# Fourteen one-hot sums of a sorting pass, dealt over five units in threes instead of over seven in twos

### What is the reference?

```python
def spmm(h):
    return jax.ops.segment_sum(adj_val[:, None] * h[adj_col], adj_row, num_segments=N)
h = E
acc = E
for _ in range(LAYERS):            # 2
    h = _l2norm(spmm(h))
    acc = acc + h
graph_item_embs = acc / (LAYERS + 1)
...
select = W_K * _l2norm(sess_emb)
scores = select @ _l2norm(graph_item_embs).T
```

### Which lines change?

The table that says in which unit of a period each piece of the sort is done is written anew. The ninths are done in units 11 to 15, three in a unit (two in unit 15), where they were done in units 10 to 16, two in a unit. The copy of the halves moves from unit 16 to 15, the fold and the sum of the bad flags from 17 to 16, and the decoding with its transposition from 18 to 17. The slots stay in unit 10 and the placing in unit 19. The number and the shape of the instructions stay the same.

```diff
-        SORT = {"columns": None, "hot": (None, 1, 2), "order": 4, "pairs": 4, "codes": 5, "ranks": (6, 8, 9), "slots": 10, "bad": 17,
-                "ninths": {10: (0, 1), 11: (2, 3), 12: (4, 5), 13: (6, 7), 14: (8, 9), 15: (10, 11), 16: (12, 13)}, "copy": 16, "fold": 17, "decode": 18, "place": 19}
+        SORT = {"columns": None, "hot": (None, 1, 2), "order": 4, "pairs": 4, "codes": 5, "ranks": (6, 8, 9), "slots": 10, "bad": 16,
+                "ninths": {11: (0, 1, 2), 12: (3, 4, 5), 13: (6, 7, 8), 14: (9, 10, 11), 15: (12, 13)}, "copy": 15, "fold": 16, "decode": 17, "place": 19}
```

### Where does the old version spend its time?

The page is one execution under the profiler, slowest core; times in us unless marked ns, Lnnn a source line. Parts: engine busy times, 40 slices in busy tenths (PEclk is TensorE's granted clock), DMA queues, the critical chain, the costliest instruction groups (busy, mean ns, idle before and its releaser), DMA issues.

```text
span 2868.5 us, 93784 instructions
## 1 busy us (share of the span) xinstructions
PE 2489.0 (87%) x34877; PEld 2046.2 (71%) x34878; DVE 2019.0 (70%) x6234; ACT 1768.4 (62%) x4447; POOL 1932.9 (67%) x1940
## 2 busy tenths in 40 slices
PE   3888888998888888988599999999999999668888
PEld 2777777787777777777388888788888888524444
DVE  6788888778787788874367777777866676524554
ACT  1566666666666666667166666666666666434554
POOL 6777776666666666664677777777777777377640
PEclk9999999999999999999599999999999999856999
DMA  7422212112121121211522222222222222222334
GB/s 144 65 52 52 54 50 53 47 48 51 49 52 43 49 52 48 53 47 37 148 54 70 69 64 67 61 69 69 69 61 68 62 68 62 50 53 54 133 123 179
DMA packets 177953, 193.51 MB, mean 67 GB/s; under 512 B 97374, under 2 KB 136248, under 8 KB 177496
## 3 DMA queue, kind: packets, MB, share of 16 engines
q0 software_dynamic: 61824, 126.67, 18.0%
q1 hardware_dynamic: 115672, 60.75, 7.7%
HBM read 148.77 MB, written 38.51 MB: 65 GB/s over the span
## 4 chain that ended last, share of the span: by engine, by line
PE 40%; POOL 30%; issue 14%; DVE 8%; ACT 6%; SPq 1%; DMA 0%; DVEq 0%; POOLq 0%; ACTq 0%
POOL arena L648 30%; PE py L759 9%; PE win L771 6%; PE win L738 5%; PE pt L802 4%; PE py L771 3%; ACT stages L1075 2%; PE pm L748 2%; PE py L958 2%; PE pt L949 2%; DVE arena L1402 2%; DVE temps L1476 1%; ACT arena L1063 1%; DVE stages L1433 1%; PE win L967 1%
## 5 line engine op out<-in xcount | busy, mean ns | idle before, releaser
L648 POOL DMA_INDIRECT arena<-in_L_rec_E,idx_ring x849 | 887.5, 1045 | 409.3 <-issue 242.9
L648 POOL DMA_INDIRECT arena<-h_scratch,idx_ring x849 | 814.7, 960 | 301.0 <-issue 258.4
L759 PE MATMUL py<-gnat,arena 128*32 128x128 f32 x20400 | 717.6, 279 | 67.1 <-ACT stages L1075 43.7
L1063 ACT ACTIVATE arena<-pm,stages 128x512 f16<-128x512 f32 (+1 forms) x714 | 458.6, 642 | 319.3 <-PE pm L748 313.1
L759 PEld LDWEIGHTS py<-gnat,arena 128*32 128x32 f32 x20400 | 527.2, 111 | 151.0 <-issue 82.0
L1429 DVE TENSOR_SCALAR stages<-arena,stages 128x128 f32<-128x128 f32 x1275 | 362.8, 363 | 231.5 <-PE win L771 114.9
L771 PE MATMUL win<-stages 128*128 128x128 f32 x3400 | 511.6, 292 | 1.1 <-DVE stages L1429 0.8
L1082 ACT ACTIVATE arena<-arena,stages 128x512 f32<-128x512 f16 (+1 forms) x714 | 483.5, 677 | 22.2
L771 PEld LDWEIGHTS win<-stages 128*128 128x128 f32 x3400 | 420.6, 193 | 97.9 <-issue 96.9
L1402 DVE TENSOR_SCALAR arena<-arena 128x128 f32<-128x128 f32 x1712 | 461.5, 358 | 40.9 <-PE win L738 31.6
L738 PE MATMUL win<-arena 128*128 128x128 f32 x2852 | 392.2, 287 | 69.7 <-DMA arena<-h_scratch,idx_ring 47.1
(11 more groups left out here) (241 smaller groups left out, 2687.3 us busy)
## 6 DMA issues: line engine op xcount, KB each, us to landing
scores<-stages SPq DMA_DIRECT2D x24, 768.0 KB, 3.4
arena<-in_L_rec_E,idx_ring POOLq DMA_INDIRECT x849
arena<-h_scratch,idx_ring POOLq DMA_INDIRECT x849
h_scratch<-temps SPq DMA_DIRECT2D x24, 256.0 KB
small<-in_L_rec_E SPq DMA_DIRECT2D x24, 256.0 KB
g_scratch<-temps SPq DMA_DIRECT2D x24, 256.0 KB
scores<-arena SPq DMA_DIRECT2D x8, 768.0 KB, 4.5
arena<-g_scratch,cidx POOLq DMA_INDIRECT x100, 2.5
```

The source lines that it names most:

```text
L648: nc.gpsimd.indirect_dma_start(dst, None, src, bass.IndirectOffsetOnAxis(ap=index, axis=0)).then_inc(s, 16)
L759: last = mm(brow_ps[at, c * D:(c + 1) * D], oh[:, u % 2, c * P + j * TILE:c * P + (j + 1) * TILE], gnat_b[:, min(b % CH * LANES + j, BLK - ...
L1063: nc.scalar.activation(dist[:, 0:n], bcol_ps[:, 0:n], ACT.Abs, bias=minus_lane).then_inc(dist_done, 1)
```

### What were the times without the change?

| what | value |
|---|---|
| time, median of 3 runs | 2865.26 us (2864.28 to 2870.33) |
| the profiled execution: time, span | 2870.33 us, 2868.5 us |
| mean granted TensorE clock | 0.941 |
| PE busy | 2489.0 us (87%) |
| DVE busy | 2019.0 us (70%) |
| ACT busy | 1768.4 us (62%) |
| POOL busy | 1932.9 us (67%) |
| window 100 to 1300 us (in layer 0) | PE 1077.20, DVE 964.65, ACT 808.35, POOL 814.78 us of 1200 |
| L802 (sums of the ninths) | 123.6 us busy, 94.7 us idle before it, 94.4 of them ended by DVE L1512 |

### What happened to the run time?

New time over old: 1.0085, so slower.

| | before | after |
|---|---|---|
| time, median of four runs | 2867.59 us (2864.28 to 2870.33) | 2892.52 us (2885.12 to 2896.91) |
| span of the profiled execution | 2868.5 us | 2894.4 us |
| PE busy | 2489.0 us | 2505.5 us |
| DVE busy | 2019.0 us | 2017.8 us |
| L802: busy, idle before it | 123.6, 94.7 us | 145.6, 79.4 us |

The ratio is 1.0085, 95% interval 1.0059 to 1.0110: the change made the kernel 25 us slower. The first placing starts at 78.7 us before and 80.1 us after, the last at 1288.4 and 1317.8 us, so 28 us are lost in 16 periods of layer 0; from the last placing to the end it takes 1580.1 us before and 1576.6 us after, so layer 1, which sorts nothing, loses none.

The account below looks back on a forecast made before the run. TensorE was taken to pace layer 0's periods, save one wait each. 2.7 us gained less 1.6 to 1.8 of stall left about 1 us a period, 16 us; weighed with the slow clock, 9 us off: 2856 us, range 2844 to 2869.

Parts of the forecast that it names:

- The bottleneck: Layer 0: TensorE paces the periods except for one wait in each, about 5 us at unit 10's first ninth.
- the slow clock: TensorE after the long wait: slow stretch gone in half of the cases; otherwise about 1 us a period lost, net near zero.
- The gain of the later start: TensorE goes on to unit 11 without the long wait in unit 10; unit 11 ends some 2.7 us earlier.
- wait terms: TensorE in unit 11: of 5.2 us, some 2.2 stay at the first ninth, about 1.2 move to the block select.
- the price of a third ninth: Each third ninth of a unit, on two buffers: about 0.45 us of stall, in four units 1.6 to 1.8 us.
- The strongest way to the other side: Slow stretch stays and covers the ninth 2 handshake; units 10 and 16 wait for ScalarE's copies: 0.5 us a period lost, 2873 us.

### Why was the prediction wrong?

The forecast was 2856 us, faster; the change measured 2892.52 us against 2867.59, slower by 25 us. Its cause is the handshake on two buffers. A ninth is a one-hot and a record that VectorE writes into one buffer and TensorE sums in six matmul instructions; the change deals three to a unit of work instead of two, and starts them one unit later. A unit with three ninths makes VectorE wait until TensorE has used the first of them before it can make the third, and TensorE then waits for that third. Given a third buffer and nothing else, the changed kernel fell from 2892.52 to 2835.56 us, and the kernel before with the same third buffer stayed where it was (ratio 0.9994). So the handshake, with what the clock adds to it, cost 57 us, the rest of the change gave 27 to 32 us, and the difference is the loss.

**The bottleneck was read rightly.** TensorE paced the periods and had one long wait in each, 5.2 us at the first ninth, because the chain of small VectorE instructions that finds the edges' slots lay straight ahead of it. To start the ninths one unit later helps: done alone, in pairs, it gave 29 us (2838.95 us, with 17.6 us of new waits for the later placing in it, and with 12 us less lost to the slow clock); with threes and three buffers it gave 27 us against the kernel before with three buffers (2835.56 against 2862.64).

**The gain of the later start was put too high.** The prediction had unit 11, the first with ninths, end 2.7 us earlier in each of 16 periods, 43 us; 27 to 32 us were measured. Its wait terms were near: 1.2 us for the block select and 2.2 us for the first ninth were forecast, 1.25 and 1.84 us are in the trace, with 0.34 us for ScalarE's copy beside them. But the 2.7 us don't follow from these terms: 5.2 us of wait less 2.2 less 1.2 is 1.8 us, 29 us in 16 periods, and that is about what came. The trace shows where more was to be had and was lost. In one period of each kernel, from the start of unit 10's last block sums until unit 11's gathers and sums and the first two ninths are done, it is 2.4 us less (8.39 against 10.80 us), but in the kernel before the slow clock lay over unit 11, and now it lies over unit 12, where 32 matmuls of the gather take 1.94 us against 1.08. The prediction had booked the slow clock apart, as an even chance.

**The step that failed is the price of a third ninth.** The prediction gave it 0.45 us, 1.6 to 1.8 us a period, as VectorE's 0.79 us plus a semaphore less one ninth of 0.44 us on TensorE. With the third buffer 57 us came back, 3.56 us a period, twice the term. The trace shows two parts that were left out. First, the buffer came free late: VectorE started 0.68 us after TensorE began the first ninth, not 0.44, so the round trip was 0.68 + 0.79 + 0.06 = 1.53 us against the 0.88 us of the two ninths that hide it, and the wait was 0.65 us. Second, a ninth behind a wait takes longer than one in a row: 0.58 us from its start to the next work (754.86 to 755.44 in the changed kernel's trace), where in a row of three it adds 0.43 us (1.24 - 0.81). So in the units at full clock a third ninth cost 1.30 us where 0.43 would do: from the start of the first ninth to the next work 0.81 us pass with two, 2.11 us with three on two buffers, and 1.24 us with three on three buffers. That is 0.87 us for each of three units. In unit 11, at half clock, TensorE's own pace hid more of the round trip: the third ninth came 0.18 us late, and the three took 3.04 us against 2.44 with three buffers. Together these make 3.2 us a period, and most of the rest up to 3.56 is the clock's (below).

With the measured sizes the sum comes out: 1.8 us gained and 3.56 us paid is 1.8 us lost a period, 28 us in 16 periods, which is what the trace shows between the first placing and the last (1209.7 against 1237.7 us). Told by TensorE's time it is the same sum: the ninths' idle and busy time grew from 218.3 to 225.0 us, the waits ahead of the gathers (L759) from 42.5 to 46.0 us, and those ahead of the block sums (L771) from 0.3 to 18.9 us (both between 40 and 1330 us), 29 us together.

The Trainium skill, in Perfetto Trace Analysis, section Per-engine timelines (Tensor Engine Instruction), has the reported end of a matmul as an estimate, with PSUM's acknowledgement and the semaphore behind it. By that, a matmul's end in a timeline is too early a moment for its buffer to be free; the trace agrees, as the last matmul of the first ninth ends 0.55 us after the ninth's start (753.33 to 753.88) and VectorE starts 0.14 us behind that. Of the 0.24 us by which the forecast had this moment too early that is somewhat more than half; the rest comes from reckoning with 0.44 us, half of a row of twelve overlapped matmuls, where the sixth of them ends at 0.55.

**The slow clock stayed, and was a side matter.** The prediction held it even that the stretch behind the long wait at half clock would go. It didn't. Granted clock of TensorE in and behind the waits of one period of the changed kernel (us, PE busy, PEclk, DMA share, GB/s):

```profile
736.00:738.40 2.40, 2.06 (x42) 1.00 0.18 55
738.40:742.60 4.20, 1.19 (x12) 0.87 0.20 53
742.60:744.30 1.70, 1.63 (x12) 0.50 0.27 72
744.30:746.00 1.70, 1.52 (x10) 0.50 0.14 39
746.00:748.00 2.00, 2.00 (x34) 0.50 0.13 33
748.00:749.00 1.00, 1.00 (x10) 0.84 0.25 66
749.00:751.00 2.00, 1.35 (x19) 1.00 0.24 66
```

TensorE was busy for 1.19 of the 4.20 us in which the clock fell to 1.2 GHz. In the same period the kernel before stood still for 5.20 us and then ran at 0.50 as well:

```profile
721.00:727.00 6.00, 0.86 (x6) 1.00 0.22 55
727.00:729.00 2.00, 1.94 (x14) 0.50 0.25 66
729.00:730.60 1.60, 1.60 (x28) 0.56 0.21 51
730.60:732.00 1.40, 1.40 (x18) 1.00 0.21 47
```

An estimate of what the slow clock costs is busy time times (1 - granted clock), summed from 60 to 1350 us in slices of half a microsecond. It is 38.0 us before, 42.8 us after, and 35.9 us in the changed kernel with three buffers: by these executions some 5 of the 25 us lost are the clock's, and some 7 of the 57 us that the third buffer takes back, so most of the handshake's price is the handshake itself. It is 34.3 us with threes that start early, and 26.1 us with pairs that start late. In that last kernel the slow stretch did go in 4 of 16 periods, behind nearly the same waits: 0.34, 1.13 and 1.83 us stood in one period in which the clock stayed at 1.00, and 0.34, 1.17 and 1.86 us in the next one, in which it fell to 0.50. So the clock gave some 12 us of that run's 29, and why it fell behind one and not behind the other stays open. The Trainium skill, in TensorE: Matmul & The Clock Gate, section What's actually happening, has two states of this clock, 1.2 and 2.4 GHz and nothing between; the rows agree, as 0.87, 0.84 and 0.56 are means over a slice in which it switched.

**The strongest way to the other side was not what made the loss.** It was 2873 us, by the slow stretch and by units without a ninth waiting for ScalarE. Both came in part: the slow stretch stayed and hid most of unit 11's third ninth, and the waits for ScalarE's copies ahead of the gathers rose from 35.6 to 39.0 us between 200 and 1300 us, far too little for the loss. The handshake stood in the sum as a fixed price with no spread of its own, and so the range ended at 2869 us.

### What carries over to other kernels?

With N buffers between two engines, at most N pieces of a burst can be made ahead; the next one needs a round trip, which begins when the consumer begins the first. Price it from start to start across both engines (here 1.53 us: 0.68 until the producer restarts, 0.79 to make, 0.06 to be taken), not from half the consumer's running row, and set against it the time that the consumer works on the N pieces it has (here 0.88 us); what is left over is a wait. So deal out work in bursts of no more pieces than there are buffers, or add a buffer with the larger burst: here that turned 25 us of loss into 32 us of gain, while the buffer alone gave nothing.

### What did the runs show of the hardware?

- A group of six small matmuls (L802) adds 0.41 to 0.43 us to a running row of them at full clock, and takes 0.58 us to the next work when it comes alone behind a wait.
- VectorE restarted 0.14 us after the end that the trace gives to the last matmul it waited for, and 0.68 us after the start of that group of six.
- TensorE fell to 1.2 GHz once a period in both kernels, whether it had stood still for 5.2 us in one piece or for 3.4 us in three pieces with 2 us of work between them. With pairs and the late start, waits of nearly the same sizes were followed by the fall in 12 of 16 periods and not in 4. Splitting the wait saved the clock in a part of the periods at best.
